# The last two pairs meet their table early: by way of the output, then through the big product like any other pair

## The edit

For pairs 63 and 62, in this order, x is multiplied by the pair's table first. The two x are loaded untransposed in period 4 into the space of the spent weight words. In periods 40 to 43 (pair 63) and 48 to 51 (pair 62) ScalarE and GpSimd split one quarter of it (64 rows, 512 columns) into high and low parts; one matmul in the period after multiplies the quarter by the table, ScalarE takes down one half and VectorE adds the other. The product y goes to the pair's own place in the output in period 49 or 57, and is loaded from there, instead of x, for the usual transposing and scaling. In periods 56 to 59 GpSimd adds the bias to the untransposed x, by halves; that addition was done in periods 57 and 59 on whole pairs. Pairs 62 and 63 then have no stage 3: VectorE scales the big product back and adds x plus bias, straight from PSUM. The sum of pair 61 moves from GpSimd to VectorE, its store to ScalarE's queue. Rounds 10 to 13 are unrolled, which were in the loop.

```diff
-    END_S3 = 4
-    EARLY_X = PAIRS - TWO * SLOTS
+    EARLY_X = 4
+    ENDS = [LAST, LAST - 1]
+    FIRST_PICK = 4
+    FIRST_SPLIT = 5 * TWO * SLOTS
+    END_STEP = 2 * GP
+    FIRST_BIAS = FIRST_SPLIT + len(ENDS) * END_STEP
+    END_BY_WAY = [FIRST_SPLIT + n * END_STEP + 2 * GP + 1 for n in range(len(ENDS))]
...
-            with eng.Fori(F16 // SLOTS, ROUNDS - 2) as r:
+            with eng.Fori(F16 // SLOTS, FIRST_SPLIT // SLOTS) as r:
                 one(r)
-            one(ROUNDS - 2)
-            one(ROUNDS - 1)
+            for r in range(FIRST_SPLIT // SLOTS, ROUNDS):
+                one(r)
...
+                if isinstance(pair, int) and pair + SLOTS in ENDS:
+
+                    sp.wait_ge(s_xt, pair + 1)
+                    sp.wait_ge(s_end_there, DMA * (ENDS.index(pair + SLOTS) + 1))
+                    load_quarters(pair + SLOTS, s, out_pairs)
...
+                if isinstance(pair, int) and pair in END_BY_WAY:
+                    n = END_BY_WAY.index(pair)
+                    sp.wait_ge(s_end_y, GP * (n + 1))
+                    sp.dma_start(out_pairs[ENDS[n], :, :], end_y[n][:, :]).then_inc(s_end_there, DMA)
...
+            def end_low(i):
+
+                n, b, h = end_piece(i)
+                x_rows = end_x[ENDS[n]]
+                pool.wait_ge(s_end_hi, i + 1)
+                nc.gpsimd.tensor_tensor(end_g[b][rows(1 - b), cols(h)], x_rows[rows(b), cols(h)],
+                                        end_g[b][rows(b), cols(h)].bitcast(fp32), ALU.subtract).then_inc(s_end_lo, 1)
+                pool.wait_ge(s_end_lo, i + 1)
+
+            def end_bias(pair, h):
+                x_rows = end_x[pair]
+                pool.wait_ge(s_end_x, DMA * TWO)
+                nc.gpsimd.tensor_tensor(x_rows[:, cols(h)], x_rows[:, cols(h)], bias_bc[:, cols(h)], ALU.add
+                                        ).then_inc(s_end_xb, 1)
...
                     bias_on_sum(pair - 2, (s - 2) % SLOTS)
+                    if end_split(pair) is not None:
+                        pool.wait_ge(s_biased, pair - 1)
+                        end_low(end_split(pair))
+                    if isinstance(pair, int) and FIRST_BIAS <= pair < FIRST_BIAS + GP:
+                        n, h = divmod(pair - FIRST_BIAS, HALVES)
+                        end_bias(LAST - 1 + n, h)
                     if scaled(pair + 3) and not s % TWO:
 
                         scale_x((s + 3) % SLOTS)
...
+            def end_take_down(i, two):
+
+                n, b, h = end_piece(i)
+                act.wait_ge(s_end_o, i + 1)
+                nc.scalar.activation(end_y[n][rows(b), cols(h)], g_ps[two][0][rows(1 - b), :], ACT.Copy
+                                     ).then_inc(s_end_down, 1)
...
+            def end_add_up(i, two):
+                n, b, h = end_piece(i)
+                dve.wait_ge(s_end_down, i + 1)
+                nc.vector.tensor_tensor(end_y[n][rows(b), cols(h)], g_ps[two][0][rows(b), :],
+                                        end_y[n][rows(b), cols(h)], ALU.add).then_inc(s_end_y, 1)
...
+                nc.vector.scalar_tensor_tensor(x_rows[:, c], g_ps[pair % TWO][h][:, c.start - h * NH:c.stop - h * NH],
+                                               inverse[:, pair % SLOTS:pair % SLOTS + 1], x_rows[:, c], ALU.mult, ALU.add
+                                               ).then_inc(s_end_res, 1)
...
+                    if end_third_of(pair) is not None:
+                        end_add_up(end_third_of(pair), (s + 1) % TWO)
...
+            def end_third(i, two, before):
+
+                n, b, h = end_piece(i)
+                pe.wait_ge(s_ghi, GP * before + BP)
+                pe.wait_ge(s_glo, GP * before + BP)
+                pe.wait_ge(s_end_w, n * BP + b + 1)
+                pe.wait_ge(s_end_hi, i + 1)
+                pe.wait_ge(s_end_lo, i + 1)
+                nc.tensor.matmul(g_ps[two][0][:, :], end_w[n][b][:, :], end_g[b][:, cols(h)], start=True, stop=True
+                                 ).then_inc(s_end_o, 1)
...
+                    if end_third_of(pair - 1) is not None:
+                        pe.wait_ge(s_end_y, end_third_of(pair - 1) + 1)
                     high(two, 0, True)
+                    if end_third_of(pair) is not None:
+                        end_third(end_third_of(pair), (s + 1) % TWO, pair - 1)
                     low16(two, 0, False)
...
-                        low16(two, 1, True, range(END_S3))
-                        stage3(LAST - 1, (LAST - 1) % TWO)
-                        low16(two, 1, True, range(END_S3, KT))
-                        high(two, 1, False)
-                        return
                     low16(two, 1, True)
                     high(two, 1, False)
-                    stage3(pair - 1, (s - 1) % TWO)
+                    if not (isinstance(pair, int) and pair == LAST):
+                        stage3(pair - 1, (s - 1) % TWO)
                     return
```

More of the change, by code:

```diff
@@ L112, in plain, with end_split, end_third_of, end_piece @@
         return isinstance(pair, int) and PLAIN <= pair < PAIRS
+    def end_split(pair):
+        n, i = divmod(pair - FIRST_SPLIT, END_STEP) if isinstance(pair, int) else (-1, 0)
+        return n * GP + i if 0 <= n < len(ENDS) and i < GP else None
+    def end_third_of(pair):
+        return end_split(pair - GP) if isinstance(pair, int) else None
+    def end_piece(i):
+        return i // GP, i % GP // HALVES, i % HALVES
     def later_third(pair):
@@ L121, in at_least, with end_sums @@
             eng.wait_ge(semaphore, value)
+    def end_sums(pair):
+        return END_PIECES if pair == LAST else [cols(h) for h in range(HALVES)]
     ctx = ExitStack()
@@ L163, in cond_ffn_residual @@
         res = [sb(f"res{s}", [P, O], fp32) for s in range(SLOTS)]
-        end_w = [sb(f"end_w_{n}", [P, P], fp32r) for n in ("hi", "lo")]
-        end_g = [sb(f"end_g_{n}", [P, O], fp32r) for n in ("hi", "lo")]
+        end_g = [sb(f"end_g{b}", [P, T], fp32r) for b in range(BP)]
+        end_w = [[sb(f"end_w{n}_{b}", [P, 2 * D], fp32r) for b in range(BP)] for n in range(len(ENDS))]
+        end_y = [table[:, :, :].rearrange("p s d -> p (s d)"), sb("end_y62", [P, T], fp32)]
         xt_hi.append(end_g[0][:, :].rearrange("p (k m) -> p k m", k=KT))
@@ L171, in cond_ffn_residual @@
         o_ps = [pb(f"o_ps{b}", [P, O], fp32) for b in range(BP)]
-        end_ps = g_ps[(LAST - 1) % TWO]
         end_x = {LAST - 1 + n: wq_words[:, n * KT // 2:(n + 1) * KT // 2, :].bitcast(fp32).rearrange("p k o -> p (k o)")
@@ L212, in cond_ffn_residual @@
         s_res = sem("result_ready")
-        s_end_zero = sem("end_w_zeroed")
+        s_end_x = sem("end_x_loaded")
+        s_end_xb = sem("end_x_plus_bias_ready")
         s_end_w = sem("end_w_ready")
-        s_end_hi = sem("end_g_hi_ready")
-        s_end_lo = sem("end_g_lo_ready")
-        s_end_o = sem("end_half_done")
+        s_end_hi = sem("end_x_high_ready")
+        s_end_lo = sem("end_x_low_ready")
+        s_end_o = sem("end_half_multiplied")
+        s_end_down = sem("end_half_low_down")
+        s_end_y = sem("end_y_half_ready")
+        s_end_there = sem("end_y_in_output")
         s_end_res = sem("end_piece_ready")
@@ L244, in pair_of, with load_group, load_quarters @@
                     ap[bass.ds(pair, 1), :, :].rearrange("a p t -> (a p) t"))
-            def load_group(pair, s, g):
+            def load_group(pair, s, g, rows_of=x_pairs):
                 sp.dma_start(xq[s][g * Q:(g + 1) * Q, :, :],
-                             pair_of(x_pairs, pair)[:, g * TQ:(g + 1) * TQ].rearrange("(q c) t -> c q t", q=NQ)
+                             pair_of(rows_of, pair)[:, g * TQ:(g + 1) * TQ].rearrange("(q c) t -> c q t", q=NQ)
                              ).then_inc(s_xq[s], DMA)
-            def load_quarters(pair, s):
+            def load_quarters(pair, s, rows_of=x_pairs):
                 for g in GROUPS:
-                    load_group(pair, s, g)
+                    load_group(pair, s, g, rows_of)
             def load_x(pair, s):
@@ L284, in period @@
             def period(pair, s, r):
-                if exists(pair + SLOTS):
+                if isinstance(pair, int) and pair + SLOTS in ENDS:
+                    sp.wait_ge(s_xt, pair + 1)
+                    sp.wait_ge(s_end_there, DMA * (ENDS.index(pair + SLOTS) + 1))
+                    load_quarters(pair + SLOTS, s, out_pairs)
+                elif exists(pair + SLOTS):
                     sp.wait_ge(s_xt, pair + 1)
@@ L293, in period @@
                     store_sum(PLAIN - 1, (PLAIN - 1) % SLOTS, r)
+                if isinstance(pair, int) and pair in END_BY_WAY:
+                    n = END_BY_WAY.index(pair)
+                    sp.wait_ge(s_end_y, GP * (n + 1))
+                    sp.dma_start(out_pairs[ENDS[n], :, :], end_y[n][:, :]).then_inc(s_end_there, DMA)
                 if isinstance(pair, int) and pair == EARLY_X:
                     for last in end_x:
```

(117 more changed lines are left out.)

## The computation

```python
def _L0_cond_ref(x, condition, weights):
    W = weights[condition]                       # 16 tables of 64 x 64, one picked per batch
    return jnp.einsum('bct,bcd->bdt', x, W)      # x: (128, 64, 1024)

def _L0_ffn_ref(x, w_q, scale, bias):
    w = w_q.astype(jnp.float16) * scale[None, :] # 1024 x 1024
    out = jnp.einsum('bsi,io->bso', x, w)
    return out + bias

x = x + _L0_ffn_ref(_L0_cond_ref(x, itok_B_0_15, L0_cond_weights), w_q, scale, bias)
```

## The kernel as it stood

| what | value |
|---|---|
| median of 3 runs | 538.89 us (538.74 to 539.54) |
| the profiled execution | 539.21 us, span 537.5 us |
| TensorE (PE) busy | 530.0 us, 99% |
| VectorE (DVE) busy | 446.1 us, 83% |
| ScalarE (ACT) busy | 453.8 us, 84% |
| GpSimd (POOL) busy | 411.5 us, 77% |
| chain that ended last | PE 97% |
| bias addition on GpSimd, L342, 60 times | mean 2161 ns; 68.1 us idle before it, for VectorE's L654 |
| start of the DMA that adds x, L346, 60 times | mean 885 ns; 23.1 us idle before it, 21.8 of it for VectorE's factors, L611 |
| granted clock of TensorE | 0.999 |

### One profiled run, no edit

The page is one execution under the profiler, slowest core; times in us unless marked ns, Lnnn a source line. Parts: engine busy times, 40 slices in busy tenths (PEclk is TensorE's granted clock), DMA queues, the critical chain, the costliest instruction groups (busy, mean ns, idle before and its releaser), DMA issues.

```text
span 537.5 us, 9580 instructions
## 1 busy us (share of the span) xinstructions
PE 530.0 (99%) x2356; PEld 350.9 (65%) x2356; DVE 446.1 (83%) x552; ACT 453.8 (84%) x706; POOL 411.5 (77%) x259
## 2 busy tenths in 40 slices
PE   8999999999999999999999999999999999999996
PEld 4787866666666666666666666666666666666663
DVE  6898788988888888888888888888888888888865
ACT  5998789898898888988988988988988988987864
POOL 2456888887787887787887787887787887889983
PEclk9999999999999999999999999999999999999999
DMA  8837787877977778887778878778878779984744
GB/s 236 219 79 180 202 205 202 191 182 208 211 180 199 183 184 216 190 188 207 173 188 224 183 187 207 170 197 227 172 188 202 173 201 223 218 231 110 216 106 186
DMA packets 57312, 102.75 MB, mean 191 GB/s; under 512 B 6449, under 2 KB 40498, under 8 KB 57298
## 3 DMA queue, kind: packets, MB, share of 16 engines
q1 hardware_dynamic: 47762, 70.34, 41.2%
q0 software_dynamic: 8640, 31.46, 35.6%
q10 hardware_dynamic: 896, 0.79, 0.5%
HBM read 69.01 MB, written 33.55 MB: 191 GB/s over the span
## 4 chain that ended last, share of the span: by engine, by line
PE 97%; DMA 1%; SPq 1%; issue 0%; DVEq 0%; DVE 0%; ACT 0%
PE g_ps L764 39%; PE g_ps L771 36%; PE o_ps L847 11%; PE g_ps L751 10%; DMA xq<-in_x_dram 1%; PE g_ps L794 1%; PE g_ps L873 0%; SPq L260 0%; SPq L247 0%; DVEq L124 0%; DVE xt L632 0%; ACT xt_hi L473 0%; SPq L262 0%; PE g_ps L783 0%; DVE wq_words L700 0%
## 5 line engine op out<-in xcount | busy, mean ns | idle before, releaser
L764 PE MATMUL g_ps<-w,xt_hi 128*128 128x512 f32 x896 | 237.0, 407 | 0.0
L625 DVE TENSOR_TENSOR gg<-g_ps,gg 64x512 fp32r<-64x512 f32 x252 | 173.6, 689 | 49.9 <-ACT gg L462 43.6
L771 PE MATMUL g_ps<-w,lo 128*128 128x512 f16 x896 | 204.0, 380 | 0.0
L462 ACT ACTIVATE gg<-g_ps 64x512 fp32r<-64x512 f32 x252 | 148.2, 588 | 59.2 <-PE g_ps L764 52.3
L764 PEld LDWEIGHTS g_ps<-w,xt_hi 128*128 128x128 f32 x896 | 168.6, 188 | 42.5
L342 POOL TENSOR_TENSOR res<-res,bias_bc 128x1024 f32<-128x1024 f32 x60 | 129.6, 2161 | 68.1 <-DVE res L654 68.1
L654 DVE TENSOR_TENSOR res<-o_ps,low 64x1024 f32<-64x1024 f32 x120 | 146.7, 1222 | 8.0 <-ACT low L483 4.4
L771 PEld LDWEIGHTS g_ps<-w,lo 128*128 128x128 f16 x896 | 81.1, 98 | 105.0 <-issue 15.8
L333 POOL TENSOR_TENSOR lo<-xt,xt_hi 128x1024 f16<-128x1024 f32 x56 | 141.2, 2521 | 2.0 <-PE g_ps L751 1.8
L483 ACT ACTIVATE low<-o_ps 64x1024 f32<-64x1024 f32 x124 | 125.2, 1009 | 2.1 <-PE o_ps L847 0.5
L619 DVE STREAM_TRANSPOSE xt<-xq 128x1024 f32<-128x1024 f32 x62 | 77.2, 1245 | 20.1 <-POOL xq L349 19.0
(11 more groups left out here) (64 smaller groups left out, 176.2 us busy)
## 6 DMA issues: line engine op xcount, KB each, us to landing
xq<-in_x_dram SPq DMA_DIRECT2D x252, 128.0 KB, 3.7
out_dram<-res SPq DMA_DIRECT2D x62, 512.0 KB, 3.1
res<-in_x_dram POOLq DMA_DIRECT2D x60, 512.0 KB, 5.6
wq_words<-in_x_dram SPq DMA_DIRECT2D x2, 512.0 KB, 7.4
res<-in_x_dram SPq DMA_DIRECT2D x2, 512.0 KB, 4.3
out_dram<-wq_words SPq DMA_DIRECT2D x3, 256.0 KB, 2.0
xq<-in_x_dram ACTq DMA_DIRECT2D x4, 128.0 KB, 3.7
wq_words<-in_L_ffn_w_q_dram SPq DMA_DIRECT2D x4, 128.0 KB, 4.3
```

Of the source, the lines that this page charges most:

```text
L462: nc.scalar.activation(gg[two][b][rows(b), cols(h)], g_ps[two][h][rows(b), :], ACT.Copy).then_inc(s_ghi, 1)
L625: nc.vector.tensor_tensor(gg[two][b][rows(1 - b), cols(h)], g_ps[two][h][rows(b), :], gg[two][b][rows(b), cols(h)].bitcast(fp32), ALU.subtract
L764: last = nc.tensor.matmul(g_ps[two][h][:, :], xt_hi[two][:, k, :], w[:, k, cols(h)], start=(first and k == 0), stop=(not first and k == KT ...
L771: last = nc.tensor.matmul(g_ps[two][h][:, :], lo16[two][:, k, :], w16[:, k, cols(h)], start=(first and k == 0), stop=(not first and k == K ...
```

## Measured

The edit cost 0.98% of the run time.

| what | before | after |
|---|---|---|
| median | 538.95 us (6 runs, 538.74 to 539.54) | 544.40 us (6 runs, 544.27 to 544.79) |
| ratio, 95% interval | | 1.0098 (1.0088 to 1.0108): 1.0% slower |
| span of the profiled execution | 537.5 us | 542.8 us |
| TensorE busy | 530.0 us, 99% | 531.7 us, 98% |
| granted clock of TensorE | 0.999 | 0.999 |

A forecast was written before the change was run, and what follows sets the result against it. The prediction took TensorE to bound the kernel: 538.9 us, less 1.25 for its own work and 0.5 at the end, plus about 4.0 of stalls from GpSimd's additions, gives 541.1 us, range 537.2 to 543.2.

The forecast's parts named there:

- What bounds the kernel, and the path of the loss: TensorE, busy 99%, sets the pace; GpSimd's additions delay scaling, transpose and sum of the batches, for which stage 3 waits.
- The lag of the ring: Twelve GpSimd additions between bias addition and scaling: two periods lag by roughly 0.93 + 0.55 us, six times over 8.9 us.
- What would be given back: Lag not reaching TensorE: 1.8 us by its lengthened periods, about 1.4 by undisturbed periods, 1.44 absorbed before stage 3.
- TensorE's own work: At the end 0.93 and 2.16 us leave the chain, eight table matmuls add 1.84 us: net 1.25 us less.
- The shorter end: After the last matmuls, the first of three last stores leaves early, its half of pair 63 ready mid-period: 0.5 us saved.
- The sum: Whole kernel: 538.9 - 1.25 - 0.5 + 4.0 = 541.1 us, the 4.0 being stalls of TensorE.
- The other side: Half-partition work is short on GpSimd, the ring's drift stays within 1.44 us: 537.3 us; chance of faster 0.22.

## Review

### Why the prediction was wrong: the ring on GpSimd fell further behind than its durations say

The change made the kernel slower, 544.40 against 538.95 us, and its main cause is the place of GpSimd's twelve additions, eight subtractions and four bias sums. They stand between the bias addition and the scaling of x, in a ring: GpSimd scales x of a later pair, VectorE transposes it and then makes the sum of the batches, GpSimd adds the bias to that sum and scales the next x. When only these additions were moved behind the scaling and the start of the adding DMA, in the same periods and with all other work kept, the kernel took 536.49 us, 7.9 less than with the change and 2.7 less than the kernel before, which took 539.21 beside it.

- **What bounds the kernel, and the path of the loss: right.** The prediction let TensorE set the pace, and let the additions delay scaling, transpose and the sum of the batches until stage 3 has to wait for that sum. In the loop before, TensorE ran without a gap. In the changed kernel stage 3 began at 378.35, for example, after 1.23 us of idle time that the sum of the batches ended.
- **The lag of the ring, forecast as 0.93 us in an even and 0.55 in an odd period, six times over 8.9 us: this step failed.** Measured were 11.7 us. The forecast put in the duration of an addition, 1.29 us, less the room of the ring, and no waits. Two of the subtractions cost 2.25 us instead of 1.48 (4.51 us in each of their two groups of four periods); two of the bias sums, which have no such waits, 1.3 (2.65 us in their four periods).

  The difference lies in the waits of GpSimd for its own work around a subtraction that moves 64 rows to the other 64. In the even period of the changed kernel the bias addition ends at 343.44, the subtraction begins 0.08 us later, and the scaling begins, at 344.91, 0.10 us after the subtraction's end: 1.47 us from bias to scaling instead of none. Of the 0.36 us of room between scaling and transpose (before, 344.53 to 344.89) only 0.26 could be used, as the transpose still begins 0.10 us after the scaling (346.03 to 346.13). In the odd period the scaling follows the start of the DMA that adds x, and that start stands 0.30 us behind the subtraction (352.18 + 1.30 to 353.78). From the end of the bias addition to the DMA start it takes 1.68 us there, and took 0.73 before (350.87 to 351.60): 0.95 us more, where 0.55 was forecast. With eight plain additions of 1.17 us without waits in the same places, the kernel before took 542.41 us, 3.2 more; with eight subtractions and their waits 546.41, 7.2 more. Additions with waits, or subtractions without, were not run, so the share of the waits is read from the gaps.
- **What would be given back (1.8 us by TensorE's own longer periods, 1.4 by undisturbed periods, 1.44 by the time that stage 3 had in hand): 4.6 us forecast, 3.8 measured.** Of the 11.7 us of lag 7.9 reached TensorE. 8.9 less the three terms is also 4.2 to 4.3 and not the 4.0 that the prediction put in. The parts were wrong too. The table matmuls do not run in periods 41 to 44 and 49 to 52, the period after the split, as the prediction and the description of the change have it: they run four periods after it, in 44 to 47 and 52 to 55 (the timeline shows one at 371.41, in period 44). There they lengthen TensorE's periods by 0.24 us each after most of the lag has been built up, and let the ring catch up before its next group. The time that stage 3 has in hand is not spent once but comes back between the groups: 1.2 to 1.4 us were absorbed in each of the three.
- **TensorE's own work, 1.25 us less: right.** With the additions moved away the table matmuls delay stage 3 by 1.93 us in all (-0.12 to 1.81), and 0.93 and 2.16 us are gone from the end: 1.2 us less.
- **The shorter end, 0.5 us because the first of three last stores leaves early: the sign was right by luck.** From the last matmul to the end of the span it took 4.9 us before, 3.5 with the change and as much with the additions moved: 1.4 us less. But the issue of the last store ended 1.5 us after the last matmul before (534.12 against 532.63) and 1.4 after the change (540.73 against 539.29). What the kernel before ended with was GpSimd: its DRAIN was over at 537.3, 5.0 us after its last addition, the sum of pair 62, while SyncE had its stores by 536.2. The change lets VectorE make the sum of that pair, and GpSimd's last addition ends 5.3 us before the last matmul. That is about 1.1 us of the 1.4. SyncE had its stores 3.6 us after the last matmul before and 3.3 with the change; why these 0.3 us are gone is open. In the two kernels with eight extra operations put into the kernel before, GpSimd still makes that sum, and the end took 4.9 us again. A run with that sum alone moved was not made, so the cause of the shorter end is read from the traces.
- **The sum.** Forecast were 4.0 - 1.25 - 0.5 = +2.2 us, measured in the spans 7.9 - 1.2 - 1.4 = +5.3 us. The time lay above the range because the stalls were twice the forecast: of the 3.9 us between them 2.8 are the lag, 0.8 the smaller part given back, and 0.3 the slip from 4.3 to 4.0. The end took 0.9 us of them back.
- **The other side, that work on half of the partitions is short on GpSimd and only the shorter end shows (537.3 us; its own terms give 537.15): it is not short.** 64x512 took 1.27 to 1.30 us in the changed kernel. 128x512 took 1.29 us in the kernel before, where GpSimd had idled ahead of it, and 1.17 as a plain addition right behind the bias addition.

The Trainium skill's page GPSIMD Engine Reference says in its section "2.1 Instruction dispatch" that "Consecutive Pool instructions are not a barrier between Q7 cores": a core may start the next instruction while others still write, so that work that crosses partitions needs a wait on the producer's semaphore. The traces agree with this: put into the kernel before without waits, the plain addition begins at 343.34, 0.05 us before the bias addition ends at 343.39; with them the subtraction of the changed kernel begins 0.08 us after it.

### What to carry to other kernels

An engine's share of busy time, 77% of GpSimd here, says nothing of where in its order there is room. Ahead of the scaling, a subtraction of 1.3 us cost TensorE 0.8 us (3.1 to 3.3 for four) and a bias sum of 1.2 us 0.4 (1.5 for four). Behind it they cost TensorE nothing: GpSimd idled there for 1.0 to 1.5 us before the next bias addition anyway. So before work goes to an engine with idle time, look at what ended each idle stretch, follow the ring through the other engines, and put the work behind the piece of the ring that others wait for. When a ring has only 0.36 us of room in one period and 0.73 in the next, the waits around an instruction have to be in the sum as well as its duration. At the end of a kernel, look at the DRAIN of every queue too: the engine that ends the span need not be the one that stores or multiplies last.

### What the runs showed of the hardware that was not expected

- On GpSimd half the rows were no faster: the subtraction of 64x512 took 1.27 to 1.30 us, the addition of 128x512 1.29 us where GpSimd had idled ahead of it and 1.16 to 1.18 right behind the bias addition.
- A wait of GpSimd for its own instruction left a gap of 0.08 to 0.10 us ahead of the next arithmetic and 0.30 us ahead of a DMA start. Without it the plain additions began 0.04 to 0.05 us before the bias addition ended, and the DMA starts 0.06 us before the addition did.
- A stall of TensorE costs more than the idle time that the waits show. After a standstill stage 3 takes 1.01 us to the next group (359.87 to 360.88), and 0.92 in the kernel before (358.87 to 359.79). And idle time counts from the end of a matmul of 0.39 us, though in flow the next one begins 0.23 us after its start. That makes about 0.25 us for each of seven stalls; two more delays of 0.2 us each, in periods 58 and 59, show no idle time. So 5.7 us of idle time (2.38, 2.51 and 0.83 us in the three groups) stand beside 7.9 us of delay.
- GpSimd's DRAIN at the end of the program was over 5.0 us after its last addition in all five traces (before, 532.3 and 537.3; with the change, 534.0 and 539.0), VectorE's 0.1 us after its last operation.
